# Token routing in 16-bit integers: one VectorE comparison for the lane one-hot, border arithmetic behind it

### Which function is being tuned?

```python
def reference(x, itok_BxS_13_99985, ctx_2048, L0_ffn_weight, L0_ffn_bias):
    ...
        tid = jnp.clip(token_ids, 0, VOCAB - 1)
        expert_ids = jnp.minimum(tid // tokens_per_expert, E - 1)
        out = jnp.zeros_like(hidden_states)
        for e in range(E):
            g = jax.nn.silu(jnp.einsum('bsd,fd->bsf', hidden_states, Wg[e]))
            u = jnp.einsum('bsd,fd->bsf', hidden_states, Wu[e])
            y = jnp.einsum('bsf,df->bsd', g * u, Wd[e])
            out = jnp.where((expert_ids == e)[..., None], y, out)
        return out
    ...
        bw = binarize_weight(weight)
        return jnp.einsum('bsi,oi->bso', x, bw) + bias
    ...
    x = x + _L0_xattn_ref(_layernorm(x, axis=-1), itok_BxS_13_99985, ctx_2048, ctx_2048, ctx_2048)
    x = x + _L0_ffn_ref(_layernorm(x, axis=-1), L0_ffn_weight, L0_ffn_bias)
    return x
```

### What was edited?

The slot, lane and tile become 16-bit integers, the tile kept as the multiple of 128 (`base`) that a mask leaves. The one-hot of the lane is one VectorE comparison of 128 x 2048 elements between a table that GpSimd writes (`iota_lane`, 16-bit, the lane repeated for every chunk) and the lane, repeated for every lane of the table. The chunk is now the innermost axis of both one-hots, so the slot matmuls read their operands 16 elements apart. ScalarE and GpSimd make no part of the one-hot. VectorE's work on the borders comes behind `tile_val`, and TensorE waits for `first` before it goes on to the next weight blocks.

```diff
@@ tables and tiles
-        iota_lane = sb("iota_lane", [P, P], f16)
+        iota_lane = sb("iota_lane", [P, P, NC], i16)
+        iota_base = sb("iota_base", [P, NT, NC], i16)
         iota_item = sb("iota_item", [P, NIP])
-        token_no = sb("token_no", [P, NC])
+        token_no = sb("token_no", [P, NC], f16)
...
-        slot = sb("slot", [P, NC], i32)
-        lane_i, tile_i = sb("lane_i", [P, NC], i32), sb("tile_i", [P, NC], i32)
-        lane, tile = sb("lane", [P, NC]), sb("tile", [P, NC])
-        lane_off = sb("lane_off", [P, ACT_CHUNKS, P], f16)
-        lane_hot = sb("lane_hot", [P, NC, P], f16)
-        tile_hot = sb("tile_hot", [P, NC, NT])
-        tile_val = sb("tile_val", [P, NC, NT], f16)
+        slot = sb("slot", [P, NC], i16)
+        lane, base = sb("lane", [P, NC], i16), sb("base", [P, NC], i16)
+        lane_hot = sb("lane_hot", [P, P, NC], f16)
+        tile_hot = sb("tile_hot", [P, NT, NC], f16)
+        tile_val = sb("tile_val", [P, NT, NC], f16)
...
+        def by_tile(ap):
+
+            return ap.unsqueeze(1).broadcast_to([P, NT, NC])
@@ GpSimd
-            for table, pattern, by_lane in ((iota_lane, [[1, P]], 0), (iota_item, [[1, NIP]], 0),
-                                            (token_no, [[1, NC]], NC), (lane_no, [[1, 1]], 1)):
+            for table, pattern, by_lane in ((iota_base, [[P, NT], [0, NC]], 0), (iota_lane, [[1, P], [0, NC]], 0),
+                                            (token_no, [[1, NC]], NC), (iota_item, [[1, NIP]], 0),
+                                            (lane_no, [[1, 1]], 1)):
                 g.iota(table[:], pattern=pattern, base=0, channel_multiplier=by_lane,
...
-            pool.wait_ge(s_iotas, 4)
-            pool.wait_ge(s_route, R["lane"])
-            for c in range(DVE_CHUNKS, DVE_CHUNKS + POOL_CHUNKS):
-                last = g.tensor_scalar(lane_hot[:, c], iota_lane[:], lane[:, c:c + 1], None, ALU.is_equal)
-            last.then_inc(s_lane_hot, 1)
@@ ScalarE
-            act.wait_ge(s_iotas, 1)
-            act.wait_ge(s_route, R["lane"])
-            for c in range(ACT_CHUNKS):
-                a.activation(lane_off[:, c], iota_lane[:], ACT.Abs, bias=lane[:, NC - ACT_CHUNKS + c:][:, 0:1],
-                             scale=-1.0).then_inc(s_lane_off, 1)
-            act.wait_ge(s_lane_off, ACT_CHUNKS)
-            a.activation(lane_hot[:, NC - ACT_CHUNKS:], lane_off[:], ACT.Relu, bias=ones[:, 0:1],
-                         scale=-1.0).then_inc(s_lane_hot, 1)
@@ VectorE
+            after("rank")
+            with nc.allow_low_precision(reason="whole numbers below 2^11"):
+                step("slot", v.tensor_reduce(slot[:], rank[:].rearrange("p e c -> p c e"), AX.X, ALU.add))
+            after("slot")
+            step("lane", v.tensor_scalar(lane[:], slot[:], P - 1, None, ALU.bitwise_and))
+            step("base", v.tensor_scalar(base[:], slot[:], T - P, None, ALU.bitwise_and))
+            dve.wait_ge(s_iotas, 5)
+            after("base")
+            step("tile_hot", v.tensor_tensor(tile_hot[:], iota_base[:], by_tile(base[:]), ALU.is_equal))
+            step("lane_hot", v.tensor_tensor(lane_hot[:], iota_lane[:],
+                                             lane[:].unsqueeze(1).broadcast_to([P, P, NC]), ALU.is_equal))
+            after("tile_hot")
+            step("tile_val", v.tensor_tensor(tile_val[:], tile_hot[:], by_tile(token_no[:]), ALU.mult))
             step("first_i", v.tensor_copy(first_i[:], ps_first))
-            after("rank")
-            with nc.allow_low_precision(reason="whole numbers below 2^12"):
-                step("slot", v.tensor_reduce(slot[:], rank[:].rearrange("p e c -> p c e"), AX.X, ALU.add))
             step("last_i", v.tensor_scalar(last_i[:], ps_first, float(P - 1), None, ALU.add))
-            after("slot")
-            step("lane_i", v.tensor_scalar(lane_i[:], slot[:], P - 1, None, ALU.bitwise_and))
-            step("tile_i", v.tensor_scalar(tile_i[:], slot[:], LOG_P, None, ALU.logical_shift_right))
             step("first", v.tensor_copy(first[:], ps_first))
-            after("tile_i")
-            step("lane", v.tensor_copy(lane[:], lane_i[:]))
-            step("tile", v.tensor_copy(tile[:], tile_i[:]))
-
+            after("last_i")
             step("first_tile", v.tensor_scalar(first_tile[:], first_i[:], LOG_P, None, ALU.logical_shift_right))
             step("end_tile", v.tensor_scalar(end_tile[:], last_i[:], LOG_P, None, ALU.logical_shift_right))
-            dve.wait_ge(s_iotas, 4)
-            after("tile")
-
-            step("tile_hot", v.tensor_tensor(tile_hot[:], tile[:].unsqueeze(2).broadcast_to([P, NC, NT]),
-                                             iota_item[:, 0:NT].unsqueeze(1).broadcast_to([P, NC, NT]), ALU.is_equal))
-            for c in range(DVE_CHUNKS):
-                last = v.tensor_scalar(lane_hot[:, c], iota_lane[:], lane[:, c:c + 1], None, ALU.is_equal)
-            step("lane_hot", last)
-            after("tile_hot")
-            step("tile_val", v.tensor_tensor(tile_val[:], tile_hot[:],
-                                             token_no[:].unsqueeze(2).broadcast_to([P, NC, NT]), ALU.mult))
             after("end_tile")
             step("touched", v.tensor_tensor(touched[:], end_tile[:, 1:E + 1], first_tile[:, 0:E], ALU.subtract))
@@ TensorE
             pe.wait_ge(s_route, R["tile_val"])
-            pe.wait_ge(s_lane_hot, 2)
             for c in range(NC):
-                last = t.matmul(ps_slot, lane_hot[:, c], tile_val[:, c], start=(c == 0), stop=(c == NC - 1))
+                last = t.matmul(ps_slot, lane_hot[:, :, c], tile_val[:, :, c], start=(c == 0), stop=(c == NC - 1))
             last.then_inc(s_slot_ps, 1)
+            pe.wait_ge(s_route, R["first"])
             prep(0, range(1, KD))
             prep(1)
```

More of the change, by code:

```diff
@@ L33 @@
 EPS = 1e-5
-POOL_CHUNKS, ACT_CHUNKS = 3, 5
-DVE_CHUNKS = NC - POOL_CHUNKS - ACT_CHUNKS
 LAG = E + 1
@@ L42, in xattn_ffn @@
 def xattn_ffn(nc, x, token_ids, ctx_w, weight, bias, out):
-    f32, f32r, f16, i32 = mybir.dt.float32, mybir.dt.float32r, mybir.dt.float16, mybir.dt.int32
+    f32, f32r, f16 = mybir.dt.float32, mybir.dt.float32r, mybir.dt.float16
+    i32, i16 = mybir.dt.int32, mybir.dt.int16
     ALU, ACT, AX = mybir.AluOpType, mybir.ActivationFunctionType, mybir.AxisListType
@@ L162, in xattn_ffn @@
         s_sign16, s_sign_ps, s_sign = sem("s_sign16"), sem("s_sign_ps"), sem("s_sign")
-        s_lane_off, s_lane_hot, s_table = sem("s_lane_off"), sem("s_lane_hot"), sem("s_table")
+        s_table = sem("s_table")
         s_waited = sem("s_waited")
@@ L172, in xattn_ffn @@
             "ones", "reached0", "reached_end", "reached1", "reached2", "reached3", "onehot", "chunk_sum",
-            "rank", "first_i", "slot", "last_i", "lane_i", "tile_i", "first", "lane", "tile", "first_tile",
-            "end_tile", "tile_hot", "lane_hot", "tile_val", "touched", "items_of", "from0", "from1", "from2", "from3",
+            "rank", "slot", "lane", "base", "tile_hot", "lane_hot", "tile_val", "first_i", "last_i", "first",
+            "first_tile", "end_tile", "touched", "items_of", "from0", "from1", "from2", "from3",
             "shift", "shift_step", "at_least", "item_expert_f", "shift_at", "item_shift", "item_tile_f",
```

### What did one profiled run look like?

One profiled execution on the slowest core, in us unless ns is written; L12 is line 12 of the kernel. 1 busy time (PEld: TensorE's weight loads), 2 busy tenths in 40 slices (PEclk: granted clock), 3 DMA queues, 4 the chain that ended last, 5 costly groups with the idle time before them and its releaser, 6 DMA issues.

```text
span 198.9 us, 3852 instructions
## 1 busy us (share of the span) xinstructions
PE 178.1 (90%) x923; PEld 144.4 (73%) x924; DVE 121.1 (61%) x257; ACT 82.6 (42%) x145; POOL 117.4 (59%) x217
## 2 busy tenths in 40 slices
PE   0669999999999989999999999999999999999740
PEld 0567988888888867787878787878778787887430
DVE  4976889663755656565666556464656555555860
ACT  3664576393442536344342424252525334141400
POOL 3766676752062667566667675766757577554650
PEclk9999999999999999999999999999999999999996
DMA  5759983540200010101010100101010101101021
GB/s 146 278 129 350 391 280 120 161 109 0 53 2 3 0 53 3 53 0 53 2 53 0 53 12 40 53 0 53 0 53 0 53 3 54 53 0 56 2 105 53
DMA packets 6173, 14.32 MB, mean 72 GB/s; under 512 B 1296, under 2 KB 1296, under 8 KB 6160
## 3 DMA queue, kind: packets, MB, share of 16 engines
q0 software_dynamic: 2560, 8.39, 12.3%
q1 hardware_dynamic: 3600, 5.78, 8.6%
HBM read 9.97 MB, written 4.20 MB: 71 GB/s over the span
## 4 chain that ended last, share of the span: by engine, by line
POOL 26%; issue 20%; PE 12%; ACT 5%; DVE 4%; POOLq 2%; DVEq 0%; ACTq 0%
POOL rs L281 7%; POOL out_rows L314 6%; POOL out_rows_dram L321 5%; ACT h L408 5%; POOL var L278 3%; POOL nm L296 2%; PE ps_y L760 1%; PE ps_y L758 1%; PE ps_y L759 1%; POOL rs_in L288 1%; PE ps_m L789 1%; PE ps_z L760 1%; PE ps_z L759 1%; PE ps_z L758 1%; PE ps_m L790 1%
## 5 line engine op out<-in xcount | busy, mean ns | idle before, releaser
L408 ACT ACTIVATE h<-xs,nm,rs 128x512 f32<-128x512 f32 (+1 forms) x16 | 13.0, 814 | 51.2 <-POOL nm L296 51.2
L758 PE MATMUL ps_z<-ct_hi,hT_hi 128*128 x76 | 30.6, 402 | 0.0
L760 PE MATMUL ps_z<-ct_hi,hT_lo 128*128 x76 | 30.1, 396 | 0.0
L758 PE MATMUL ps_y<-ct_hi,gT_hi 128*128 x72 | 30.0, 417 | 0.0
L759 PE MATMUL ps_z<-ct_lo,hT_hi 128*128 x76 | 30.0, 394 | 0.0
L388 ACT ACTIVATE h<-xs,nm,rs_in 128x512 f32 x19 | 15.6, 820 | 31.3 <-POOL nm L291 31.2
L760 PE MATMUL ps_y<-ct_hi,gT_lo 128*128 x72 | 28.5, 396 | 0.0
L759 PE MATMUL ps_y<-ct_lo,gT_hi 128*128 x72 | 28.4, 394 | 0.0
L304 POOL TENSOR_TENSOR xs<-xs,bias_bc 128x512 f32 (+1 forms) x14 | 18.1, 1291 | 15.9 <-ACT h L408 14.9
L789 PE MATMUL ps_m<-half_sign,h2T_hi 128*128 128x512 f32 x60 | 25.0, 416 | 1.4 <-DVE h2T_lo L600 1.4
L633 DVE TENSOR_TENSOR gu<-ps_z,silu 128x512 f32<-128x512 f32 x19 | 13.1, 692 | 20.3 <-ACT silu L394 20.3
(11 more groups left out here) (166 smaller groups left out, 347.0 us busy)
## 6 DMA issues: line engine op xcount, KB each, us to landing
nat<-in_ctx_w SPq DMA_DIRECT2D x4, 1024.0 KB, 7.5
nat<-in_weight SPq DMA_DIRECT2D x1, 1024.0 KB, 13.4
xs<-in_x,token_of POOLq DMA_INDIRECT x16, 3.8
bias_bc<-in_bias SPq DMA_DIRECT2D x1, 256.0 KB, 12.7
alpha<-alpha_dram SPq DMA_DIRECT2D x1, 256.0 KB, 3.3
out_rows_dram<-out_rows,out_idx POOLq DMA_INDIRECT x14, 2.8
tid<-in_token_ids SPq DMA_DIRECT2D x1, 8.0 KB, 1.6
alpha_dram<-row_abs SPq DMA_DIRECT2D x1, 2.0 KB, 9.8
```

The source lines that it names most:

```text
L408: a.activation(h2[:], tile_of(xs, j), ACT.Identity, bias=nm2[:], scale=rs2[:]).then_inc(s_h2, 1)
L758: t.matmul(ps[:], hi[:, blk], c_hi, start=(k == 0), stop=False)
L760: last = t.matmul(ps[:], lo[:, blk], c_hi, start=False, stop=(k == KD - 1))
```

### What were the times without the change?

| | |
|---|---|
| time, median of 3 runs | 200.9 us (200.75 to 200.92) |
| span of the profiled execution | 198.9 us |
| TensorE busy | 178.1 us (90%) |
| VectorE busy | 121.1 us (61%) |
| GpSimd busy | 117.4 us (59%) |
| ScalarE busy | 82.6 us (42%) |

### What was predicted before the run?

TensorE, busy 167 of 180 us behind 19 us, was taken to bound the kernel, so token-list shifts reach the end nearly whole. Freed start-up -0.3 and slower slot loads +0.5 gave +0.2 us: 201.1 us, range 200.4 to 202.2.

### Faster or slower?

Change in run time: +0.54%.

The changed kernel takes 202.16 us (median), the kernel before 200.88 us in the same rounds: slower by 1.28 us by these medians. The ratio estimated from all the runs is 1.0054, 95% interval 1.0039 to 1.0069, which is 0.8 to 1.4 us: about half a per cent. The profiled execution's span goes from 198.9 to 200.3 us.

A forecast was written before the change was run, and what follows sets the result against it.

The forecast's parts named there:

- the long table: GpSimd's iota at the start: lasts 1.7 to 1.9 us, ends near 4.4 before tile_hot needs it; no cost in the sum.
- The hold: VectorE held up by GpSimd's iota: named only alongside an unpacked comparison, as an alternative to slow loads, for 201.7 to 202.3 us.
- a comparison that runs unpacked: VectorE's lane_hot at about 2.2 us: tile_val ends near 7.8, list about 9.3; strongest way to slower.
- the sum of +0.2 us: Whole kernel: -0.3 us from the earlier list, +0.5 us from slower slot loads, giving 201.1 us.
- Two elements a cycle: VectorE's 2048-column lane_hot comparison: about 1.15 us if packed, held likelier than 2.2 us unpacked.
- Spread loads: TensorE's slot matmuls take weights 16 elements apart: 16 loads double from 0.51 us, costing 0.5 us more.
- The gain of 0.3 us: Ahead of the token list: GpSimd's share of lane_hot goes and the border chain starts earlier, freeing some 0.3 us.
- The list sets the end: TensorE's first product needs gathered rows, so a shift of token_of, at 8.57 us, reaches the end nearly whole.

### Why the loss came: a cost left out of the sum

**The main cause.** GpSimd's table of 2048 columns, 2.26 us long from 2.32 us on, holds VectorE's comparisons of the token ids with the experts' bounds: 2.24 us in place of 0.33 for the same three instructions, so that all of the routing starts 1.9 us late. Some 0.7 us of that is made good by the faster comparison and the borders moved out of its way; the list of tokens comes at 9.77 us in place of 8.57, TensorE's first product at 20.04 in place of 18.94, and TensorE's work behind it is the same (167.10 and 167.16 us). Writing that table in the old kernel, read by nothing, made it slower by 0.82% (0.62 to 1.03%; 202.64 us). Keeping the changed kernel's single comparison and its moved borders, but with a table of 256 columns and the weights 2 elements apart, brought it back to a ratio of 1.0000 (0.9982 to 1.0018; 200.65 us). Adding the long table to that kernel, unread, gave 202.02 us again, the loss of the change (ratio 1.0064 against 1.0054, within their intervals).

**The step that failed.** The prediction sized the long table at 1.7 to 1.9 us, asked only whether it ends before the first instruction that reads it, and took it to cost nothing. It ended in time for that reader; what it cost was another engine's instructions that don't touch it. The hold was named, but only together with a comparison that runs unpacked, for 201.7 to 202.3 us; the comparison ran packed, and the hold came all the same. So the sum of +0.2 us (201.1 us) fell short of the measured +1.28 us (202.16). Two things in it were luck. The time lies 0.04 us inside the range of 200.4 to 202.2, whose upper part stood for a case that did not come about. And the sum had the right sign only by the 0.5 us for the doubled loads, which in the changed kernel cost nothing.

What is held depends on the instruction's form. With these comparisons written as two-tensor operations, beside the same table of 2.26 us, they took 0.35 us, and the kernel 201.29 us. With a table of 5.33 us, two-tensor comparisons (0.35 us) and a reduction (0.26 us) ran beside it, while a tensor-and-scalar mask of 16 columns took 3.05 us in place of 0.17. The Trainium skill, page "SBUF — State Buffer", section "Who interferes with whom", has VectorE and GpSimd share a port pair that `tensor_scalar` can take when it uses two ports for one tensor, that a two-tensor operation contends for only with GpSimd's reads, and for which whoever comes second waits for the whole instruction. The runs agree in all three: 2.24 us, 0.35 us beside a table that is only written, and the end of the held instruction within 0.1 us of the table's. That the held comparisons used two ports for one tensor is not shown.

**Two elements a cycle: right.** The prediction took about 1.15 us for the 2048 columns if packed, 2.2 if not; measured 1.22 us. The layout with only 2 elements side by side kept it at 1.22. The Trainium skill, page "VectorE: DVE Perf Modes", section "Mode 2×_1P — pack two bf16 into one 32-bit read", asks for 16-bit operands with neighbouring elements, and has two-tensor operations in it; this comparison, 1.22 us for 2048 columns, agrees.

**Spread loads: size right, place wrong.** The prediction doubled the 16 slot loads from 0.51 us and added 0.5 us to the sum. They did take 1.10 us, and 0.58 with the columns 2 elements apart. But in the changed kernel they are hidden: the copy that makes the list (`token_of`) stands behind the border arithmetic in VectorE's order, and this ends as late as the slot matmuls do (9.86 and 9.68 us). With a table of 2048 columns still written, but loads of 0.58 us, the list came at 9.89. Only with the hold away did the loads show: with the two-tensor comparisons and the columns still 16 apart the list came at 8.93, VectorE idle 0.92 us for TensorE, ratio 1.0032 (1.0014 to 1.0050). That the loads are the whole of that loss is not shown by one edit alone; with the short table and the columns 2 apart the list came at 8.33 us.

**The gain of 0.3 us: right for the list, not shown in the time.** The prediction gave back 0.3 us for GpSimd's share of the one-hot taken off the path. With the short table and the weights 2 elements apart the list came 0.24 us earlier than before; the time's interval of ±0.18%, or 0.36 us, can't show that.

**The list sets the end: right.** By the medians, a list later by 0.36 us (two-tensor comparisons), 1.20 (the changed kernel), 1.76 (the unread table in the old kernel) and 4.29 (the table of 5.33 us) made the kernel slower by 0.40, 1.28, 1.75 and 4.38 us.

### What carries over to other kernels?

A table written on GpSimd "in its idle time" need not be free if VectorE is at work: read from the timeline which of VectorE's instructions fall within it, and in what form, before asking who reads the table. Look for an instruction whose duration grew though its operands did not; its end, set beside what ended at that moment on the other engine, names a suspect, and the table written alone, with nothing to read it, is the test. Here a shorter table brought the held comparisons from 2.24 to 0.58 us, and writing them as two-tensor operations to 0.35. And a cost counts only where nothing else ends as late: the doubled loads cost nothing until the hold ahead of the borders was gone.

### What was not expected of the hardware?

The time of GpSimd's 16-bit iota follows its runs as well as its columns. 2048 columns as 128 runs of 16 equal values took 2.26 us, and as 1024 runs of 2 took 5.33. 256 columns as 16 runs of 16 took 0.41, and as 128 runs of 2 took 0.78. That is 3.07 us for 896 more runs and 0.37 us for 112 more, by both pairs an estimate of 3.3 to 3.4 ns a run. Why was not tried.
